# Two merged stages for a graph network: dense blocks interleaved with the sparse work on edges

**Profile.** How to read it: one execution, slowest core, us unless ns; L and a number is a source line. 1 busy time by engine, 2 the same in 40 slices (tenths; PEclk the granted TensorE clock), 3 DMA queues, 4 the chain that set the end, 5 groups by cost and what they waited for, 6 DMA issues and landing times. The chain is left out here.

```text
span 3482.8 us, 49786 instructions
## 1 busy us (share of the span) xinstructions
PE 2995.9 (86%) x12713; PEld 2052.1 (59%) x12713; DVE 2362.2 (68%) x6275; ACT 1700.2 (49%) x3085; POOL 1708.2 (49%) x2225
## 2 busy tenths in 40 slices
PE   8999999999999999999787997979967588666554
PEld 5666666666666666666554886868844354433332
DVE  4778787777777787777644775767868644345666
ACT  4556665666565656666454664646634222111110
POOL 0000000087787877773012655646655365775777
PEclk9999999999999999999898998989989767676555
DMA  2323232222232345444387775867866455443222
GB/s 64 90 84 95 84 95 83 82 74 79 73 85 70 88 134 148 143 137 123 89 290 231 250 254 189 267 212 237 269 205 192 123 173 173 118 143 103 85 84 65
DMA packets 456521, 486.01 MB, mean 140 GB/s; under 512 B 50669, under 2 KB 382000, under 8 KB 456416
## 3 DMA queue, kind: packets, MB, share of 16 engines
q1 hardware_dynamic: 395490, 368.79, 34.5%
q0 software_dynamic: 60928, 116.00, 12.0%
HBM read 214.27 MB, written 270.55 MB: 139 GB/s over the span
## 5 line engine op out<-in xcount | busy, mean ns | idle before, releaser
L984 ACT ACTIVATE h_t<-mm,b_s 128x512 f32<-128x512 f32 x784 | 490.1, 686 | 531.7 <-PE mm L786 525.4
L786 PE MATMUL mm<-h_t,w_s 128*128 128x512 f32 (+2 forms) x1400 | 624.8, 589 | 1.0 <-ACT h_t L984 0.8
L582 POOL DMA_INDIRECT got<-h_tab,idx_now x448 | 447.6, 999 | 140.5 <-issue 132.7
L786 PE MATMUL mm<-high,w_hi 128*128 128x512 f32 (+2 forms) x1120 | 450.7, 402 | 2.5 <-ACT high L984 2.4
L786 PEld LDWEIGHTS mm<-h_t,w_s 128*128 128x128 f32 x1400 | 260.8, 192 | 299.4 <-issue 277.6
L786 PE MATMUL mm<-high,w_lo 128*128 128x512 f32 (+2 forms) x1120 | 433.8, 387 | 0.0
L582 POOL DMA_INDIRECT got<-g_tab,idx_now x336 | 346.2, 1030 | 98.2 <-issue 91.5
L1311 DVE SCALAR_TENSOR_TENSOR g_t<-u_t 128x512 f32<-128x512 f32 x294 | 196.6, 686 | 268.5 <-ACT u_t L992 268.4
L774 PE MATMUL ga<-ident,scaled 112*128 112x112 f32 x1232 | 168.7, 283 | 219.6 <-ACT scaled L1045 101.3
L1345 DVE TENSOR_TENSOR_SCAN h_t<-keep,h_t,ga 128x448 f32<-128x448 f32 (+1 forms) x252 | 276.4, 1134 | 111.9 <-PE ga L774 103.5
L786 PE MATMUL mm<-low,w_hi 128*128 128x512 f32 (+2 forms) x1120 | 343.0, 405 | 8.6 <-DVE low L1305 8.6
(11 more groups left out here) (151 smaller groups left out, 6027.0 us busy)
## 6 DMA issues: line engine op xcount, KB each, us to landing
state_x<-new SPq DMA_DIRECT2D x112, 448.0 KB, 4.8
h_tab<-g_rows_pair SPq DMA_DIRECT2D x112, 448.0 KB, 5.4
state<-state_x SPq DMA_DIRECT2D x112, 448.0 KB, 4.2
g_tab<-g_rows_pair SPq DMA_DIRECT2D x194, 256.0 KB, 2.4
x_t<-in_x_turned SPq DMA_DIRECT2D x97, 256.0 KB, 3.3
g_tab<-y_rows SPq DMA_DIRECT2D x97, 256.0 KB
out_x<-out_rows SPq DMA_DIRECT2D x97, 256.0 KB, 2.3
g_tab<-g_rows_pair SPq DMA_DIRECT2D x84, 224.0 KB, 3.0
```

What stands on the lines that cost most here:

```text
L582: pool.indirect_dma_start(out=to, out_offset=None, in_=table, in_offset=bass.IndirectOffsetOnAxis(ap=index, axis=0)).then_inc(done, 16)
L786: last = pe.matmul(to[:, 0:cols], w, m, start=begin and i == 0, stop=end and i == len(weights) - 1)
L984: last = act.activation(to[:, i, 0:c], mm[q][i][:, 0:c], ACT.Tanh, bias=(b2_s if l else b1_s)[:, i:i + 1])
```

**Old kernel.**

- median of 3 runs: 3479.73 us (3478.91 to 3485.25)
- span of the profiled execution: 3482.8 us
- TensorE busy: 2995.9 us (86%)
- VectorE busy: 2362.2 us (68%)
- ScalarE busy: 1700.2 us (49%)
- GpSimd busy: 1708.2 us (49%)
- TensorE busy in 200 to 700 us: 497.28 of 500 us, granted clock 1.00
- the same in 2800 to 3000 us (GIN phases): 154.52 of 200 us, granted clock 0.69
- VectorE, batch statistics of 8 tiles in one go: 1.69 us
- VectorE, a small operation of the reciprocal root (128x16): 0.18 us
- GpSimd, 112 output scatters of G3: 107.9 us busy, 35.6 us idle ahead of them
- DMA moved: 486.01 MB

**Task.**

```python
def _cheb_layer(h, src, dst, dinv, W, b):
    hn = h * dinv[:, None]
    agg = jax.ops.segment_sum(hn[src], dst, num_segments=N_NODES)
    x1 = -(agg * dinv[:, None])
    return jnp.concatenate([h, x1], axis=-1) @ W + b

# Chebyshev network: 128 -> 256, three times 256 -> 256, 256 -> 128
h = jnp.tanh(_cheb_layer(x, src, dst, dinv, W1, b1))
for _ in range(3):
    h = jnp.tanh(_cheb_layer(h, src, dst, dinv, W2, b2))
h = _cheb_layer(h, src, dst, dinv, W3, b3)
y = _layernorm(x + h)

# GIN network: three layers 128 -> 128
h = y
for i in range(N_LAYERS):
    e = edge_attr @ Wl[i] + bl[i]
    msg = jax.nn.relu(h[src] + e)
    agg = jax.ops.segment_sum(msg, dst, num_segments=n)
    h = (h + agg) @ W[i] + b[i]
    h = jnp.where(h >= 0, h, NEG_SLOPE * h)
out = _layernorm(y + h)
```

**Change tried.** The kernel becomes two stages. The first has the dense Chebyshev work alone; after pair 24 the sparse steps of L1 to L5 are dealt out between its halves (a half is one layer of one block). The second has the dense GIN work, which loads y back from its table, with the steps of G1 to G3 between. All four later Chebyshev layers are now split products. The dense GIN rows are no longer stored: each edge slot carries a chain, the GIN result of its source as if that had no edge, and G2 and G3 gather from a table of 2 x 12800 rows. A sparse block is 512 slots (25 blocks). The final rows of G3 go to a table of their own and are scattered over the output after everything else. The sparse work has the banks s0, s1, s2 (and cb, zb for the chains in the second stage). Loops are unrolled, and index tiles are used in place.

The plan of the two stages, and the PSUM banks:

```diff
+def first_stage():
+    halves = [("dense", k, l, h) for k in range(PAIRS) for l in range(5) for h in range(2)]
+    halves.append(("dense_end",))
+    prep = {(0, 0, 1): ["check"], (1, 0, 0): ["flag"], (1, 3, 0): ["sort"]}
+    at = 20
+    for c in range(CHUNKS):
+        prep.setdefault((at // 10, at % 10 // 2, at % 2), []).append(("runs", c))
+        at += 3
+    prep.setdefault((PREP_COLUMNS - 1, 4, 0), []).append("rows")
+    prep[PREP_COLUMNS, 1, 0] = ["columns"]
+    prep[PREP_COEFFICIENTS, 0, 0] = ["coefficients"]
+    sparse = [("sparse", ph, s, part) for ph in range(G1) for s in range(-2, BLOCKS + 2) for part in (0, 1)]
+    first = 10 * PREP_COEFFICIENTS + 1
+    plan, done = [], 0
+    for i, half in enumerate(halves):
+        plan.append(half)
+        for what in prep.pop(half[1:], []) if half[0] == "dense" else []:
+            plan.append(("prep", *what) if isinstance(what, tuple) else ("prep", what))
+        upto = len(sparse) * max(0, i + 1 - first) // (len(halves) - first)
+        plan += sparse[done:upto]
+        done = max(done, upto)
+    assert not prep and done == len(sparse)
+    return plan
+def second_stage():
+    halves = [("gin", k, sub) for k in range(PAIRS) for sub in range(5)] + [("gin_end",)]
+    sparse = [("sparse", ph, s, part) for ph in GIN for s in range(-2, BLOCKS + 2) for part in (0, 1)]
+    plan, done = [], 0
+    for i, half in enumerate(halves):
+        plan.append(half)
+        upto = len(sparse) * (i + 1) // len(halves)
+        plan += sparse[done:upto]
+        done = upto
+    return plan + [("scatter",)]
...
+        zb = ctx.enter_context(nc.psum_tensor("zb", [P, 512], f32))
+        gin_mm = [mm[0][0], mm[1][0]]
+        z2b, cb = mm[0][1], mm[1][1]
+        s0, s1, s2 = (ctx.enter_context(nc.psum_tensor(f"s{i}", [P, 512], f32)) for i in range(3))
```

The order that it replaces:

```diff
-        def schedule(dense, phase, part):
-            k = 0
-            for what, upto in PARTS.items():
-                dense(k, upto - k)
-                k = upto
-                part(what)
-            dense(k, PAIRS + 1 - k)
-            for p in range(PHASES):
-                phase(p)
-
```

TensorE, a half (layer and block) of the dense Chebyshev work, and the products of a sparse step:

```diff
+            def dense(k, l, h):
+                mine = dense_blocks(k)
+                outs = 2 if l < 4 else 1
+                done = layer_mm if l < 4 else y_mm
+                f = lambda i: slice(i * P, (i + 1) * P)
+                if l == 0:
+                    q, tiles, rows = mine[h]
+                    c = tiles * rows
+                    pe.wait_ge(x_split, 2 * k + q + 1)
+                    wait(pe, z_ready, 2 * (k - 1) + q + 1)
+                    for i in range(2):
...
+                elif l in DENSE_SPLIT:
+                    w_hi, w_lo = (w2_hi, w2_lo) if l < 4 else (w3_hi, w3_lo)
+                    q, tiles, rows = mine[h]
+                    c = tiles * rows
+                    pe.wait_ge(h_ready, 8 * k + 2 * (l - 1) + q + 1)
+                    for i in range(outs):
+                        product(mm[q][i], [w[:, r, f(i)] for r in range(2) for w in (w_hi, w_lo)],
+                                [high[q][:, r, 0:c] for r in range(2) for _ in range(2)], c, end=False)
+                    pe.wait_ge(h_low, low_count(k, l, q))
+                    for i in range(outs):
+                        last = product(mm[q][i], [w_hi[:, r, f(i)] for r in range(2)],
+                                       [low[q][:, r, 0:c] for r in range(2)], c, begin=False)
+                    last.then_inc(done, 1)
...
+                        wait(pe, row_halves, halves_after(n - 2))
+                    if ph in SPLIT:
+                        m = n - L2 * BLOCKS
+                        pe.wait_ge(state_low, m + 1)
+                        pe.wait_ge(agg_low, m + 1)
+                    else:
+                        pe.wait_ge(scanned, n + 1)
+                    for i, bank in enumerate((s0, s1) if ph != L5 else (s0,)):
+                        f = slice(i * P, (i + 1) * P)
+                        if ph in SPLIT:
+                            weights, moving = [], []
+                            for hi, lo, at in ((state_hi, state_lo, 0), (agg_hi, agg_lo, 2)):
+                                for r in range(2):
+                                    wh, wl_ = w2_hi[:, at + r, f], w2_lo[:, at + r, f]
+                                    weights += [wh, wl_, wh]
+                                    moving += [hi[:, r, :], hi[:, r, :], lo[:, r, :]]
+                        elif ph == L1:
...
+                        last = product(bank, weights, moving, SB)
+                    last.then_inc(mm_done, 1)
```

ScalarE, the same half:

```diff
+            def dense(k, l, h):
+                q, tiles, rows = dense_blocks(k)[h]
+                c = tiles * rows
+                bias = b2_s if l else b1_s
+                if l < 4:
+                    act.wait_ge(layer_mm, 8 * k + 2 * l + q + 1)
+                    if l + 1 in DENSE_SPLIT:
+                        for i in range(2):
+                            act.activation(high[q][:, i, 0:c], mm[q][i][:, 0:c], ACT.Tanh, bias=bias[:, i:i + 1])
+                    for i in range(2):
+                        last = act.activation(h_t[q][:, i, 0:c], mm[q][i][:, 0:c], ACT.Tanh, bias=bias[:, i:i + 1])
+                    last.then_inc(h_ready, 1)
+                if l == 0 and k:
+                    copy_z(k - 1, h)
```

VectorE, the same half, and the normalization of a pair of blocks:

```diff
+            def norm_rows(k, evacuated, done):
+                mine = dense_blocks(k)
+                for q, tiles, rows in mine:
+                    dve.wait_ge(evacuated, 2 * k + q + 1)
+                    for j in range(tiles):
+                        last = dve.bn_stats(d_stats[:rows, q * DT + j, :], z_rows[q][:rows, j, :])
+                link(last)
+                for q, tiles, rows in mine:
+                    for j in range(tiles):
+                        last = dve.bn_aggr(d_mean_var[:rows, q * DT + j, :], d_stats[:rows, q * DT + j, :])
+                link(last)
+                link(dve.tensor_scalar(d_var[:, :], d_mean_var[:, :, 1], EPS, None, ALU.add))
+                rsqrt(d_rstd[:, :], d_var[:, :], d_a[:, :], d_b[:, :])
+                for q, tiles, rows in mine:
+                    for j in range(tiles):
+                        c = q * DT + j
+                        last = dve.tensor_scalar(z_rows[q][:rows, j, :], z_rows[q][:rows, j, :],
+                                                 d_mean_var[:rows, c, 0:1], d_rstd[:rows, c:c + 1],
+                                                 ALU.subtract, ALU.mult)
+                    last.then_inc(done, 1)
...
+            def dense(k, l, h):
+                q, tiles, rows = dense_blocks(k)[h]
+                c = tiles * rows
+                if l == 4:
+                    dve.wait_ge(y_mm, 2 * k + q + 1)
+                    dve.scalar_tensor_tensor(out=z_t[q][:, 0:c], in0=mm[q][0][:, 0:c], scalar=b3_s[:, 0:1],
+                                             in1=x_t[q][k % 2][:, 0:c], op0=ALU.add, op1=ALU.add
+                                             ).then_inc(z_ready, 1)
+                elif l + 1 in DENSE_SPLIT:
+                    dve.wait_ge(h_ready, 8 * k + 2 * l + q + 1)
+                    dve.tensor_tensor(out=low[q][:, :, 0:c], in0=h_t[q][:, :, 0:c],
+                                      in1=high[q][:, :, 0:c].bitcast(f32), op=ALU.subtract).then_inc(h_low, 1)
+                if (l, h) == (2, 0) and k + 1 < PAIRS:
+                    split_x(k + 1)
+                if (l, h) == (3, 0) and k:
+                    norm_rows(k - 1, z_evac, ln1_done)
```

VectorE, a sparse step of GIN: the leaky unit of the edges' own nodes, and of the chain of stored rows:

```diff
+                        dve.wait_ge(lin_done, n - G1 * BLOCKS + 1)
+                        dve.wait_ge(back_turned, 2 * (n - 1))
+                        wait(dve, state_out[q], before(STATE_OUT_AT, n))
+                        last = dve.scalar_tensor_tensor(out=new[q][:, 0, :], in0=lin[q], scalar=SLOPE,
+                                                        in1=lin[q], op0=ALU.mult, op1=ALU.max)
+                        if ph == G3:
+                            last.then_inc(new_half, 1)
+                            dve.wait_ge(new_half, b + 1)
+                            dve.wait_ge(res_in[q], RES_AT[n])
+                            last = dve.tensor_tensor(out=new[q][:, 0, :], in0=new[q][:, 0, :],
+                                                     in1=res[q][:, :], op=ALU.add)
+                        last.then_inc(new_ready, 1)
+                        if ph != G3:
+                            m = n - G1 * BLOCKS
+                            dve.wait_ge(chain_made, m + 1)
+                            wait(dve, chain_back, m - 1)
+                            wait(dve, chain_out[q], before(CHAIN_OUT_AT, n))
+                            dve.scalar_tensor_tensor(out=chain_new[q][:, :, :], in0=chain_lin[q], scalar=SLOPE,
+                                                     in1=chain_lin[q], op0=ALU.mult, op1=ALU.max
+                                                     ).then_inc(chain_ready, 1)
```

(106 more changed lines are left out.)

1390 lines of the change are left out of this document (609 added, 781 removed).

**After the run.** The edit cost 36.4% of the run time.

The changed kernel takes 4750.69 us (4737.89 to 4754.5, 4 runs), the kernel before 3481.38 us (3478.91 to 3485.25, 4 runs): a ratio of 1.3642, with a 95% interval of 1.3617 to 1.3667. It is 1269 us slower. The profiled execution has a span of 4751.4 us, and TensorE is busy for 3180.8 us of it (67%, against 86% before).

The account below looks back on a forecast made before the run. It took the first stage as held by normalization waits and sparse chains, ending near 2500 us (790 plus about 1700), and the GIN stage as VectorE-bound (1200); with the 135 us scatter 3835, stated as 3850 us, range 3480 to 4130.

Parts of the forecast that it names:

- the merged part: Sparse L1 to L5 steps among dense work: one chain of 14 to 15 us a hidden block, about 1700 us in all.
- the GIN stage: Second stage, bound by VectorE: about 1000 us of its work, 1200 us with chained waits.
- the first pairs: The 24 dense Chebyshev pairs ahead of the sparse work: 32 to 33 us each, 790 us.
- The dense pair: First stage: VectorE's 7 to 8 us normalization between the last layer's low parts makes TensorE wait; 32 to 33 us a pair.
- The first and fifth layers and the boundaries: In the first stage: counted with 75 hidden steps of 14 to 15 us in about 1700 us, no size of their own.
- The scatter of the final rows at the end: After everything else: 100 issues of 1.3 us, standing alone, 135 us.
- The way to the other side: Both stages: dense work fills every gap, TensorE's 2200 us and VectorE's 1050 remain; about 3385 us; chance of faster 0.16.

**Why the prediction was wrong.**

The prediction had the direction, slower, and most of the mechanisms, but it said 3850 us (3480 to 4130) for what measured 4751. Of its terms, the merged part was 610 us too small, the GIN stage 276 and the first pairs 40. The steps in turn:

- **The dense pair, 32 to 33 us by the place of the normalization: right.** It said that VectorE's normalization of 7 to 8 us, between the last layer's two low parts, keeps TensorE waiting. The normalization took 6.8 us, TensorE waited 5.2 us for it, and pairs took 33.0 us (pairs 12 to 24). The first of them, with the preparation of the edges between, were slower, so that 24 ended at 830 us where 790 was said. With the normalization cut in pieces a pair takes 27.9 us. That edit made the 24 pairs 84 us and the whole kernel 121 us faster, so this is a side cause.
- **The merged part, about 1700 us: the chain right, its size and the free gaps wrong. This is the step that failed most, by 610 us.** From the end of pair 24's dense work to the last scan of L5 it took 2310 us. The step named the work on one block of edge slots in L2 to L4 as one chain (product, tanh, turns, scans, high and low of the aggregate) of 14 to 15 us, with dense work lying in its gaps. With the merging undone the chain takes 16.0 us: the other links took 8.0 us, where the prediction had 8.3, but the product was sized at TensorE's full clock, 5.6 us, and measured 8.0, as half of it ran at 0.50 after the 5 us that the chain made TensorE wait. Merged it takes 18.5 us: dense work doesn't lie free in the gaps. Every engine works in order, and a dense activation, a low part or the splitting of x that comes next stands between two links. The traces show which link grows: over the steps of L2 to L4 the time from tanh to the scans goes from 2.9 to 6.2 us, the product gets 0.7 us shorter, and the rest stays at 4.9. In this step of the changed kernel, one of the longer ones (timeline, start us, duration us), ScalarE does a dense tanh of four parts ahead of the row copies that free the bank for the second half of the turns, and VectorE a dense low part and a splitting of x ahead of the scans:

```profile
1609.79 1.27 ACT L1014 ACTIVATE new<-s,b_s 128x512 f32<-128x512 f32 x2 [4.97 <-PE s L772]
...
1612.55 1.27 ACT L978 ACTIVATE high<-mm,b_s 128x512 fp32r<-128x512 f32 x2 [1.49 <-PE mm L772]
...
1613.71 1.27 ACT L980 ACTIVATE h_t<-mm,b_s 128x512 f32<-128x512 f32 x2
1614.85 1.10 ACT L1035 ACTIVATE new_rows<-s 128x512 f32<-128x512 f32 x2
1615.01 1.23 DVE L1286 TENSOR_TENSOR low<-h_t,high 128x1024 fp32r<-128x1024 f32 x1 [8.93 <-ACT h_t L980]
...
1615.52 0.66 PE L762 MATMUL s<-ident,scaled 128*128 128x128 f32 x4 [1.69 <-ACT new_rows L1035]
...
1617.67 0.69 DVE L1249 TENSOR_TENSOR x_lo<-x_t,x_hi 128x512 fp32r<-128x512 f32 x1
1618.28 2.45 DVE L1377 TENSOR_TENSOR_SCAN agg<-keep,agg,s 128x512 f32<-128x512 bf16 x2
...
1621.85 1.23 DVE L1388 TENSOR_TENSOR agg_lo<-agg,agg_hi 128x1024 fp32r<-128x1024 f32 x1
...
1623.22 0.77 PE L772 MATMUL s<-state_hi,w_hi 128*128 128x512 f32 x1 [7.05 <-DVE agg_lo L1388]
```

  From the tanh of one block at 1609.79 to the scans of the next 8.5 us pass; with nothing between it is 2.9. The first and fifth layers and the boundaries had some 610 us left in the sum (1700 less 75 steps of 14.5), a remainder that was not worked out; they took 979 us (L1 303, L5 461, 177 between the layers, 38 ahead of the first scan), the fifth above all with 19.2 us a step. Its product also waits for the normalized rows of an earlier block, and with the merging undone a step of it still takes 15.4 us.
- **The GIN stage, 1200 us: too small by 276.** It took 1432 us to the last scan and 1476 to the point where the scatter stands alone. VectorE was taken as what bounds it, with 1000 us of work and 200 of waits. The work was about right, 945 us in these 1476, but VectorE stood idle for the other 531 us: it is busy for 64% of the stage. With the merging undone a sparse step takes 10 to 13 us and a dense pair 19.5, and no engine is saturated in either, so here too engines wait for each other.
- **The scatter of the final rows at the end, 135 us: right.** From 4616 to 4751 us only it runs, 100 issues 1.26 us apart.
- **The way to the other side, that merging would leave each stage to its busiest engine: didn't happen,** as no engine is saturated in either stage.

The main cause of the measured outcome is that work which had run as overlapping streams became chains in which every engine waits for the next, and that the merging wins back only part of it. With the merging undone the changed kernel took 5550 us, 2076 us more than the kernel before it beside it; the merging gives 797 us of that back. What makes up the 2066 us between the profiles of these two can be read off: the sparse phases take 840 us more for L1 to L5 (1888 against 1048) and 205 us more for G1 to G3, the dense GIN work on its own 925 us, the end 130 us, and the dense Chebyshev pairs, rid of GIN, give back no more than 33 us.

Two causes have been isolated. First the sparse chain in L2 to L4, which has 580 of the 840 us: to turn a block only after the product of the block before it, put alone into the kernel before for three of its eight phases, costs 551 us (a step of 7.0 us becomes 13.7), and taken away from the same three phases of the changed kernel with the merging undone it gives 614 us (16.0 becomes 7.4). That L1, L5 and the GIN phases are longer for the same reason was not tested. Second the place of the dense GIN work: left out of the kernel before it gives only 203 us, as it stood in part in what become holes of TensorE without it (267 of 300 us busy, where it was busy all the time); as a stage of its own it takes 957 us. How the remaining part of the GIN stage's 723 us divides between its sparse steps and its dense pairs once they are merged was not measured.

In its first stage the changed kernel gives five of its eight PSUM banks to dense work and three to sparse. The product of a block takes two banks and the turn of the next block two, so that with three they can't overlap as in the kernel before. When the sparse phases L2 to L4 got all eight banks after the dense work was done, and with them the old order and a second set of high and low tiles, a step fell to 7.4 us. What the banks alone are worth, or another order with three banks, was not tried. The Trainium skill, page "Perfetto Trace Analysis", section "Matmuls", says that independent groups of matmuls "should rotate through different PSUM banks", so that emptying one overlaps the next group's matmuls. By that rule the three-bank form loses its overlap, and the traces agree: 16.0 us a step in the form with three banks, 7.4 in the form that rotates through all eight.

**What to carry to other kernels.**

To merge two streams, count first what each keeps of its own overlap: here a stream that takes 7.4 us a block when product and next turn overlap takes 16.0 as a chain, and merging has to win more than 8.6 us a block before it gains anything. Light work that fills a loop's holes is cheap there (203 us for what is 957 us alone) and should be moved only to a place with as many holes. On engines that work in order, put nothing long between two links of the chain that another engine waits for, and size a chain's products at the clock that its own pauses leave.

**What the runs showed of the hardware.**

The clock of TensorE falls by the pauses of one step. After 5 us of waiting the next twelve products of 512 columns came 0.43 us apart, and the stretch had a granted clock of 0.50 (1.2 GHz, the lower of two levels); the rest came 0.23 us apart. In a phase of such steps (L2 with the merging undone) the mean clock was 0.81 and TensorE was busy in 63% of the time (238.85 of 382 us); with the same work overlapped it was 0.98 at 97%. One hole of 5.2 us in each dense pair had a like effect: a granted clock of 0.89 from 600 to 740 us, and 1.00 once the normalization that made the hole was cut in pieces.
